# The node phase of a graph network's maximum layer moved into the last 96 tiles of its pass

### Which function is being tuned?

```python
def _L2_gnn_ref(feat, src, dst, theta_w, theta_b, phi_w, phi_b):
    h_theta = feat @ theta_w.T + theta_b
    h_phi = feat @ phi_w.T + phi_b
    diff = h_phi - h_theta
    e = h_theta[src] + diff[dst]
    out = jax.ops.segment_max(e, dst, num_segments=N_NODES)
    return jnp.where(jnp.isfinite(out), out, jnp.float32(0))
...
h = jnp.maximum(_layernorm(x, axis=-1), 0.0)
x = x + _L2_gnn_ref(h, src, dst, ...)
h = jnp.maximum(_layernorm(x, axis=-1), 0.0)
x = x + _L3_gnn_ref(h, src, dst, ...)
```

### What does the change do?

The maximum pass's loops stop at tile `LATE0` = 1568. The last 96 tiles run in 14 slots of `late_slots`, each tile group ahead of one slot of the node phase, with the tiles four further on than in the other passes (`behind`). In these slots `forth` has one PSUM bank and not two, and so has the transposing back. GpSimd only gathers; it then waits for the 14 stores (`d_stored`), which ScalarE issues. The addition of `diff` to the features is made once for all nodes ahead of the pass (`h_nm` becomes `diff + x`), and a predicated copy puts the result into `x_nm` where a node has edges. One barrier takes the place of two. In slot k TensorE transposes the maxima of block k - 1 (T), multiplies block k - 4 by the next layer's own weights (SELF) and transposes the normalized block k - 3 (HT), in this order.

```diff
-        def late_slots(ps, who, stages, eng, body, tiles, more):
+        def late_slots(ps, who, stages, eng, body, tiles, more, behind=0):
...
-                    tiles(at, slot_at(k, ps.end))
-                    at = slot_at(k, ps.end)
+                    to = slot_at(k, ps.end)
+                    if behind:
+                        to = to + behind if to < ps.end else NT
+                    tiles(at, to)
+                    at = to
                 body(k)
...
         @block.gpsimd
...
-            pool_gathers(pool, PL2, PL2.used, 1)
-            barrier(pool, "pool")
-            def loop_d(k, x, v, y, t):
...
-            skewed(pool, "pool", (D0, D1, DY, DT), loop_d)
+            pool_gathers(pool, PL2, PL2.used, 1, LATE0 // U)
+            late_gathers(pool, PL2, PL2.used, LATE0, NT)
+            arrive(pool, "pool")
+            pool.wait_ge(d_stored, 16 * NLOOP)
             pool_gathers_rows(pool, PL3a)
...
         @block.scalar
...
+            def late_backs(frm, to):
+                for n in range(frm // 4, to // 4):
+                    if n > LATE0 // 4:
+                        back_copy(n - 1, (n - 1) % 2, 1)
+                if to == NT and frm < to:
+                    back_copy(NT // 4 - 1, 1, 1)
+
+            def slot_d(k):
+                if (n := turn_of(k, 3)) is not None:
+                    DV.after(act, n, "dve.normed")
+                    act.dma_start(table_nm[3][:, n * NF:(n + 1) * NF], h_nm[:, n * NF:(n + 1) * NF]).then_inc(d_stored, 16)
+                if (n := turn_of(k, 2)) is not None:
+                    DY.after(act, n, "dve.centred")
+                    copy(DV, n, "squared", h_nm[:, n * NF:(n + 1) * NF], d_xc_f, func=ACT.Square)
+                    copy(DV, n, "std", stat[:, 3], stat[:, 2], "dve.var", func=ACT.Sqrt)
+                if (n := turn_of(k, 4)) is not None:
+                    copy(DT, n, "self", big[:, n * NC:(n + 1) * NC], bank(2, NC), "pe.SELF")
+                if (n := turn_of(k, 0)) is not None:
+                    act.wait_ge(PL2.added, tiles_before(n) + 4)
+                    if n:
+                        D1.after(act, n - 1, "pe.T")
+                    copy(D0, n, "aggc", d_aggc, agg[0:D, n * NC:(n + 1) * NC], func=ACT.Identity, bias=w("thb"))
+                    D0.after(act, n, "act.aggc")
+                    copy(D0, n, "zero", agg[0:D, n * NC:(n + 1) * NC], w("zero")[0:D].to_broadcast([D, NC]))
+                if (n := turn_of(k, 3)) is not None:
+                    copy(DT, n, "hT", d_hT[0:D], bank(4, NC, rows=D), "pe.HT", "pe.SELF<")
+
+            late_slots(PL2, "act", (D0, DV, DT), act, slot_d, late_backs, 4, 4)
...
         @block.vector
...
             setup(dve.memset(run[:, 1, :], 0.0))
+            setup(dve.memset(d_hT[D:D + 1], 1.0))
+            setup(dve.tensor_tensor(h_nm[:, :], h_nm[:, :], x_nm[:, :], ALU.add))
...
+            def late_scans(frm, to):
+                for n in range(frm // 4, to // 4 + (to == NT and frm < to)):
+                    if n < NT // 4:
+                        scan(n, n % 4, 0)
+                        if n * 4 + HALF < NT:
+                            dve_s(dve, PL2, n // 4, rel_end, range(n % 4 * 4 + HALF, n % 4 * 4 + HALF + 4))
...
+                    for j in range(4):
+                        t = n * 4 - 4 + j
+                        dve.wait_ge(PL2.summed, (t + 1 if n == LATE0 // 4 else n * 4) + U)
+                        dve.wait_ge(PL2.added, t + 4)
...
+                        dve.tensor_tensor(out=win, in0=acc, in1=win, op=ALU.add).then_inc(PL2.added, 1)
+
+            def slot_d(k):
+                rstd = stat[:, 1]
+                if (n := turn_of(k, 2)) is not None:
+                    DV.after(dve, n, "act.squared")
+                    chain(DV, n, "sumsq", dve.reduce_sum(stat[:, 1], n3(h_nm[:, nf(n)]), AX.X))
+                    chain(DV, n, "var", dve.tensor_scalar(stat[:, 2], stat[:, 1], 1.0 / D, LN_EPS, ALU.mult, ALU.add))
+                if (n := turn_of(k, 1)) is not None:
+                    v = h_nm[:, nf(n)]
+                    D1.after(dve, n, "pe.T")
+                    chain(D1, n, "y", dve.tensor_tensor(v, bank(4, NF), v, ALU.add))
+                    chain(D1, n, "keep", dve.scalar_tensor_tensor(
+                        out=d_keep, in0=n3(v), scalar=0.0, in1=no_in[:, n * C7:(n + 1) * C7, :].to_broadcast([P, C7, D]),
+                        op0=ALU.mult, op1=ALU.is_equal))
+                    hold(dve)
+                    chain(D1, n, "kept", dve.copy_predicated(x_nm[:, nf(n)], d_keep_f.bitcast(I32), v))
+                    chain(DY, n, "sum", dve.reduce_sum(stat[:, 0], n3(x_nm[:, nf(n)]), AX.X))
+                if (n := turn_of(k, 2)) is not None:
+                    DV.after(dve, n, "act.std")
+                    chain(DV, n, "rstd", dve.reciprocal(rstd, stat[:, 3]))
+                    chain(DV, n, "normed", dve.scalar_tensor_tensor(
+                        out=n3(h_nm[:, nf(n)]), in0=d_xc, scalar=0.0, in1=rstd.to_broadcast([P, C7, D]),
+                        op0=ALU.max, op1=ALU.mult))
+                if (n := turn_of(k, 1)) is not None:
+                    chain(DY, n, "centred", dve.scalar_tensor_tensor(
+                        out=d_xc, in0=stat[:, 0].to_broadcast([P, C7, D]), scalar=-1.0 / D, in1=n3(x_nm[:, nf(n)]),
+                        op0=ALU.mult, op1=ALU.add))
+
+            late_slots(PL2, "dve", (D1, DY, DV), dve, slot_d, late_scans, 2, 4)
...
         @block.tensor
...
-            def forth(i, g):
-                pe.wait_ge(scanned, i * 4 + g + 3)
+            def forth(i, g, b, ahead):
+                pe.wait_ge(scanned, i * 4 + g + ahead)
...
+            def late_back_and_sums(n):
+                back_transposes(n // 4, n % 4, 1)
+                for t in range(n * 4, n * 4 + 4):
+                    pe.wait_ge(PL2.s_ready, t + 1)
+                    if t % 4 == 0:
+                        pe.wait_ge(PL2.added, t + 4 if t == LATE0 else t)
+                    mm(late_slot(t, D), back[:, n % 2, t % 4 * D:(t % 4 + 1) * D], S[:, t % U, :]).then_inc(PL2.summed, 1)
+
+            def late_groups(frm, to):
+                for n in range(frm // 4, to // 4):
+                    forth(n // 4, n % 4, 0, 4)
+                    if n == LATE0 // 4:
+                        back_and_sums(n // 4 - 1, 3)
+                    else:
+                        late_back_and_sums(n - 1)
+                if to == NT and frm < to:
+                    late_back_and_sums(NT // 4 - 1)
...
+            def slot_d(k):
...
+            late_slots(PL2, "pe", (D1, DT), pe, slot_d, late_groups, 4, 4)
+            barrier(pe, "pe")
```

More of the change, by code:

```diff
@@ L414, in gnn @@
         at_l2 = [0, U * P // 2, U * P // 2 + 8 * P, U * P // 2 + 8 * P + 8 * D]
+        at_d = at_l2[3:]
         mask = rest[0:D, at_l2[0]:at_l2[1]].bitcast(BF16).rearrange("p (h e) -> p h e", h=2)
@@ L485, in gnn @@
         CU = Stage("cu", act="tab", dve="diff", sp="stored")
-        D0 = Stage("d0", act="aggc", pool="zero", on=dict(act=C0, pool=C0))
-        D1 = Stage("d1", pe="T", dve="y keep kept", pool="clear x", on=dict(pe=C0, dve=C1, pool=C1))
-        DY = Stage("dy", act="squared std", dve=NORM.format(""), sp="stored", on=dict(act=C1, dve=CY))
+        D0 = Stage("d0", act="aggc zero", on=dict(act=C0))
+        D1 = Stage("d1", pe="T", dve="y keep kept", on=dict(pe=C0, dve=C1))
+        DY = Stage("dy", dve="sum centred", on=dict(dve=CY))
+        DV = Stage("dv", act="squared std", dve="sumsq var rstd normed", on=dict(act=C1))
         DT = Stage("dt", pe="HT SELF", act="hT self", on=dict(pe=C1, act=CY))
         E1 = Stage("e1", pe="M", dve="mean sum", act="zero", on=dict(pe=D1, dve=D1, act=D0))
-        E2 = Stage("e2", pe="ZT", act="z", on=dict(pe=DT, act=DY))
+        E2 = Stage("e2", pe="ZT", act="z", on=dict(pe=DT, act=DV))
         E3 = Stage("e3", pe="SELF", act="zT", dve="self", on=dict(pe=CT, act=CT, dve=CU))
@@ L510, in gnn @@
         b_xc, b_sq = n3(b_xc_f), n3(b_sq_f)
+        d_hT, d_keep_f = arena[:, U * D + sum(at_d):U * D + sum(at_d) + NC], arena[:, U * D + sum(at_d) + NC:U * D + sum(at_d) + NC + NF]
+        d_xc_f, d_aggc = W[:, AT["wet"]:AT["wet"] + NF], big[0:D, (NLOOP - 1) * NC:NLOOP * NC]
+        d_xc, d_keep = n3(d_xc_f), n3(d_keep_f)
         z_f, zs_f, zT3, *zr_f = (h_nm[:, k * NC:(k + 1) * NC] for k in range(5))
@@ L543, in chunk @@
             return slice(c * n, (c + 1) * n)
-        s_tab = {lp: sem(f"rows_stored{n}") for n, lp in enumerate((AX1, CU, DY))}
+        s_tab = {lp: sem(f"rows_stored{n}") for n, lp in enumerate((AX1, CU))}
+        d_stored = sem("d_stored")
         late_stored = {lp: [sem(f"late_stored{n}_{h}") for h in range(2)] for n, lp in enumerate((BT, E2, F4))}
@@ L667, in _ @@
             mask_in(0, 1)
-            with sp.Fori(1, NIT) as i:
+            with sp.Fori(1, LATE0 // U) as i:
                 for h in range(2):
@@ L671, in _ @@
                     mask_in(i, h)
-            barrier(sp, "sp")
```

(97 more changed lines are left out.)

### What did one profiled run look like?

How to read it: one execution, slowest core, us unless ns; L and a number is a source line. 1 busy time by engine, 2 the same in 40 slices (tenths; PEclk the granted TensorE clock), 3 DMA queues, 4 the chain that set the end, 5 groups by cost and what they waited for, 6 DMA issues and landing times. The chain is left out here.

```text
span 12828.8 us, 263530 instructions
## 1 busy us (share of the span) xinstructions
PE 8621.4 (67%) x35943; PEld 5806.5 (45%) x35943; DVE 6469.7 (50%) x21918; ACT 1261.5 (10%) x2392; POOL 9452.3 (74%) x9953
## 2 busy tenths in 40 slices
PE   6888888777777777777765555556666666555555
PEld 5666666555555544555452222225444444222222
DVE  4444445555555666666664444445444445444444
ACT  1000002333333300000010000001000001000000
POOL 5777776777777577777757777777777777777777
PEclk5555557555555555555555555556555556555555
DMA  4333333444444211111111111112222221111111
GB/s 101 86 86 86 86 86 96 106 105 105 105 105 105 56 41 39 40 40 40 40 32 29 29 29 29 29 32 62 56 56 56 56 56 52 29 29 29 29 29 38
DMA packets 944989, 750.45 MB, mean 58 GB/s; under 512 B 644424, under 2 KB 659626, under 8 KB 943515
## 3 DMA queue, kind: packets, MB, share of 16 engines
q0 software_dynamic: 314592, 375.63, 12.8%
q1 hardware_dynamic: 595664, 354.91, 10.3%
q10 hardware_dynamic: 33516, 9.65, 0.3%
HBM read 649.93 MB, written 84.39 MB: 57 GB/s over the span
## 5 line engine op out<-in xcount | busy, mean ns | idle before, releaser
L1422 PE MATMUL PS<-arena 128*64 128x128 f32 (+2 forms) x23266 | 6022.3, 430 | 3717.4 <-DVE agg L366 1840.3
L1422 PEld LDWEIGHTS PS<-arena 128*64 128x64 f32 (+2 forms) x23266 | 3623.9, 222 | 5890.9 <-issue 2969.4
L314 POOL DMA_INDIRECT arena<-table,idxw x4896 | 4649.4, 950 | 1629.1 <-issue 1436.2
L283 POOL DMA_INDIRECT arena<-table,idxw x4608 | 4347.3, 943 | 1468.0 <-issue 1299.0
L366 DVE TENSOR_TENSOR agg<-PS,agg 64x128 f32 (+2 forms) x9504 | 2710.7, 285 | 4716.5 <-PE PS L1422 4240.4
L357 DVE TENSOR_SCALAR arena<-PS,rel 128x128 f32<-128x128 f32 x7880 | 2558.2, 338 | 10.2 <-issue 9.7
L1422 PE MATMUL PS<-W,arena 17*128 17x64 f32 (+3 forms) x3916 | 812.5, 403 | 28.8 <-DVE wz L1199 12.6
L1338 DVE TENSOR_TENSOR_SCAN arena<-arena,PS 64x512 f32<-64x512 bf16 x416 | 529.1, 1272 | 583.9 <-PE PS L1631 580.4
L1422 PEld LDWEIGHTS PS<-W,arena 17*128 17x128 f32 (+2 forms) x3916 | 766.9, 308 | 114.7 <-issue 107.2
L1422 PE MATMUL PS<-big 128*128 128x64 f32 x3328 | 766.5, 412 | 15.4 <-DMA big<-dst_term 12.7
L1422 PEld LDWEIGHTS PS<-big 128*128 128x128 f32 x3328 | 739.0, 327 | 65.1 <-issue 55.8
(11 more groups left out here) (135 smaller groups left out, 2430.7 us busy)
## 6 DMA issues: line engine op xcount, KB each, us to landing
arena<-table,idxw POOLq DMA_INDIRECT x9504
arena<-table SPq DMA_DIRECT2D x6144, 0.2 KB
arena<-table ACTq DMA_DIRECT2D x6144, 0.2 KB
arena<-ea_in SPq DMA_DIRECT2D x208, 256.0 KB
edge_term<-arena SPq DMA_DIRECT2D x208, 256.0 KB
big<-relative SPq DMA_DIRECT2D x208, 256.0 KB
big<-dst_term SPq DMA_DIRECT2D x1664, 32.0 KB
arena<-edge_term SPq DMA_DIRECT2D x208, 256.0 KB
```

What stands on the lines that cost most here:

```text
L283: pool.indirect_dma_start(out=ps.msg[:, j, :], out_offset=None, in_=table[ps.k], in_offset=bass.IndirectOffsetOnAxis(ap=idxw[:, j:j + 1], ...
L314: pool.indirect_dma_start(out=ps.msg[:, j, :], out_offset=None, in_=table[ps.k], in_offset=bass.IndirectOffsetOnAxis(ap=idxw[:, j:j + 1], ...
L1422: return pe.matmul(out_, lhsT, rhs, start=start, stop=stop)
```

### What were the times without the change?

| | |
|---|---|
| time, median of 3 runs | 12,837.82 us (12,834.26 to 12,841.77) |
| the profiled execution's own time | 12,830.61 us |
| its span | 12,828.8 us |
| busy: TensorE, VectorE, ScalarE, GpSimd | 8,621.4, 6,469.7, 1,261.5, 9,452.3 us |
| mean granted TensorE clock | 0.525 |

### Faster or slower?

The edit hardly moved the run time (-0.43%).

| | before | after |
|---|---|---|
| time, median of 4 runs each | 12,836.04 us (12,825.43 to 12,841.77) | 12,779.65 us (12,778.22 to 12,781.82) |
| span of the profiled execution | 12,828.8 us | 12,780.0 us |

The ratio is 0.9957, with a 95% interval from 0.994 to 0.9974: 56.4 us are saved.

A forecast was written before the change was run, and what follows sets the result against it. VectorE was taken to bound the last 96 tiles overlapped with the node phase: 175 us plus 20 behind the last tile, 195 in place of 255, saving 60 us. Forecast 12,778 us, between 12,743 and 12,818.

The forecast's parts named there:

- 195 us for the stretch: From first late gather to next pass's first gather: 175 us on VectorE plus 20 behind the last tile, instead of 255.
- VectorE sets the pace: Last 96 tiles with node phase: VectorE's 75 and 78 us, 15 of gaps and a few waits make 175 us.
- TensorE falls below VectorE: Same stretch: TensorE's 89 and 83 us make 172 at clock 0.51, less if the clock nears the first layer's 0.88.
- The addition of 6,272 columns ahead of the pass hides behind the gathers: Start of the maximum pass: the addition, about 9 us, should hide behind the 16 tiles gathered ahead.
- the 60 forecast for the stretch: From first late gather to next pass's first gather: 195 us in place of 255, so 60 us saved.
- Slower, if the slots don't overlap: Last 96 tiles: one PSUM bank chains scan, TensorE and ScalarE; 278 us, kernel 12,861 us; slower given 0.05.

### Why was the prediction right, and where it wasn't?

The prediction said that the kernel would take 12,778 us; it took 12,779.65, 56.4 us less than before. The main cause of the outcome is the overlap of the node phase with the last 96 tiles. GpSimd's gathers, which had stood still for 134.7 us while the node phase ran, now stand still for 53.6 us, and the last 96 gathers take 138.9 us in place of 120. With the same new node phase put behind all tiles, the stretch from the first gather of those 96 tiles to the next pass's first gather was 243.7 us, as against 254.9 before and 192.5 with the overlap, and the kernel took 12,831.59 us, the same as before the change (ratio 0.9997, 0.9988 to 1.0007). So 51.2 of the 62.4 us that the stretch lost are the overlap's; the new node phase by itself, with no work on GpSimd and one barrier less, is worth 11.2.

- **195 us for the stretch: 175 us of VectorE's work and waits, and 20 us behind the last tile.** The sum was right: 192.5 us. Where it divides is less sharp. The last tile was added 170.2 us after the stretch began, VectorE's slot right behind it ended at 175.2 us, and the next pass's first gather came 17.3 us later. The sum also counts VectorE's work of the last slots twice, some 6 us, in the 175 and in the 20.
- **VectorE sets the pace, 153 us of work, 15 of gaps and 7 of waits.** The sum held, but not its parts, and that it held is in part luck. VectorE was busy 144 us over the whole stretch, of which some 6 us came after those 175; so of the 175 us about 138 are work and 37, not 22, gaps and waits between engines. It isn't VectorE's pace alone either: 9.2 us more on VectorE (14 instructions of 0.62 us, 0.66 with the gap to the next) made the stretch 6.6 us longer, and 9.2 us less made it 6.3 us shorter, there with a higher clock in the seam and on another chip; with six sevenths of the next layer's own product (on TensorE) left out it was 8.7 us shorter. Behind the last gather this product holds up the last store: with it cut to one seventh, the last store was issued 180.8 us after the stretch began in place of 188.5. These are differences of single traces, and the sizes are rough: the first layer's last 96 tiles, the same in every kernel, spread by 12.1 us.
- **TensorE falls below VectorE, as the clock rises to 0.88 as in the first layer's pass.** Half right: while the gathers ran the clock was 0.64 and TensorE was busy 104 us, VectorE 112; behind them the clock was 0.50, the next layer's own product took 3.35 us in a slot as before, and TensorE was busy 45 us, VectorE 32. Over the whole stretch TensorE was busy 149.5 us and VectorE 144.3, so it did not fall below. This stretch had a clock of 0.51 to 0.66 under the gathers in the kernels with the overlap, and 0.50 to 0.66 behind them.
- **The addition of 6,272 columns ahead of the pass hides behind the gathers.** This step failed. It was reckoned that GpSimd goes on gathering while VectorE adds; the gather that began in the addition's time lasted 6.44 us in place of 0.94, a loss of 5.5 us. With the addition cut into 14 pieces no gather beside it lasted over 1.03 us. From the pass's first gather to that of the last 96 tiles there were 9.4 us more than before, and with the 14 pieces 7.1 us fewer than with one; what makes up the part beyond those 5.5 us stays open. The Trainium skill, SBUF — State Buffer, section Who interferes with whom, says that a VectorE instruction with two SBUF inputs contends with a GpSimd instruction that reads SBUF; the trace agrees, since the gather takes its indices from SBUF. That the time still came within 2 us of the forecast is luck: the loss of 9.4 us and the 2.4 us won beyond the 60 forecast for the stretch give 53.0 us by the traces, and the rest of the 56.4 us lies within what untouched stretches differ by (10.2 us less in one of them, 5.7 more in another).
- **Slower, if the slots don't overlap (278 us).** It didn't come: GpSimd did wait for TensorE's transposes, 19.7 us between 6500 and 6606 us, but tiles and slots ran side by side. Whether the one PSUM bank for the transposes makes these waits wasn't tried.

What stays open: from the next pass's first gather to that of the one after it there were 5.7 us more than before, though the change touches nothing there but its first microseconds. The seven kernels with the change, its variants among them, have 2,043.2 to 2,049.9 us there, each in one trace, and the kernel before 2,041.7. Whether that comes with the change wasn't tried.

### What carries over to other kernels?

A phase that leaves the pace-setting engine idle is worth moving over that engine's own work, and what it can win is bounded by the busiest of the other engines: add its busy time in both phases, its gaps and waits, and the tail behind the last input (here 175 and 17 us, in place of the 255 that tiles and node phase took one behind the other). Where several engines hand work round within a slot, leave room for waits (here 37 us, where 22 had been reckoned), and don't expect work put on or taken from one engine to come back whole (here 5.3 to 6.6 of 9.2 us). Look at the tail by itself: there another engine can be the fuller one, and a store that is issued by an engine with other work ahead of it waits for that work. Work put ahead of a pass isn't free because buffers are gathered ahead: look at whether it stops the engine that gathers, and cut a long VectorE instruction with two inputs in SBUF into short ones. Here that freed the gather, but the kernel's time, 12,779.56 us in one run beside 12,779.65, didn't show it.

### What did the runs show of the hardware?

One VectorE instruction with two inputs in SBUF held a GpSimd indirect gather that began beside it until it had ended. The kernel before has the same in its first pass, where 6,272 columns of `x` get a bias added. Its timeline:

```profile
2065.43 6.68 DVE L1202 TENSOR_TENSOR x_nm<-x_nm,W 128x6272 f32<-128x6272 f32 x1
2065.47 7.46 POOL L299 DMA_INDIRECT arena<-table,src_idx  x1 [0.30 <-issue]
```

The gather lasts 7.46 us in place of 0.94. The eight traces have 14 such pairs, the additions 6.68 to 6.75 us long; every gather that was held ended 0.81 or 0.82 us after the addition, however long before that it had begun (6.29 to 7.46 us in all). Gathers that the addition found running, and one that began 0.03 us after it, took 0.94 or 0.95 us. In 14 pieces of 448 columns, the like addition left the gathers at 1.01 to 1.03 us. Whether a VectorE instruction of that length with one input in SBUF would hold a gather too, no run shows.

The granted clock differed between runs of nearly the same work: with the same TensorE instructions in the last 96 tiles it averaged 0.64 in one kernel and 0.52 in another, whose VectorE had 14 instructions more, and TensorE's busy time was 104.3 us in the first and 117.9 us in the second. In comparing two such kernels by one run each, the clock of the stretch has to be read beside its length.
